# Where VectorE makes the low part of the first summed pair's columns

## What was changed

In the list of VectorE, `add_weights(1, 0)` and the transpose `turn_negated(2, 1)` leave `first_layer_work(1)` and stand between `x_lo` and `w_lo` of pair 2 (`PER_STEP[0]` is 2). VectorE's order was: transpose (2, 0), `add_columns(0, 1, 0)`, `add_weights(1, 0)`, transpose (2, 1), `x_lo(2)`, `w_lo(2)`. It becomes: transpose (2, 0), `add_columns(0, 1, 0)`, `x_lo(2)`, `add_weights(1, 0)`, transpose (2, 1), `w_lo(2)`. No instruction is added or removed, and the other engines' lists are the same.

```diff
@@ -872,8 +872,6 @@
             if j == 1:
                 turn_negated(2, 0)
                 add_columns(0, 1, 0)
-                add_weights(1, 0)
-                turn_negated(2, 1)
             elif j == 2:
                 add_columns(0, 1, 1)
                 add_weights(1, 1)
@@ -916,6 +914,10 @@
                     if not columns_first(layer, step):
                         w_lo(n, raw_of(layer, step, p), layer == 1)
                     x_lo(n, columns(layer, member, step, p))
+                    if n == PER_STEP[0]:
+
+                        add_weights(1, 0)
+                        turn_negated(2, 1)
                     if columns_first(layer, step):
                         w_lo(n, raw_of(layer, step, p), layer == 1)
                     if layer == 0:
```

## The program it belongs to

```
x_not = take(field_vectors, not_idx, axis=1)            # 2 of 8 fields; H = 1024
t     = tanh(relu(x_not @ Wn1 + bn1) @ Wn2 + bn2)       # layers 0 and 1
iv    = field_vectors.at[:, not_idx, :].set(t)
pair_fuse(pairs, W1, b1, W2, b2) = relu(concat(iv[a], iv[b]) @ W1 + b1) @ W2 + b2
result = (and_out.sum + or_out.sum + remaining fields) / count
```

## Baseline

| | |
|---|---|
| median time | 507.56 us |
| time of the profiled execution | 507.78 us |
| its span in the profile | 505.6 us |
| TensorE busy | 493.9 us (98%) |
| VectorE busy | 370.5 us (73%) |
| ScalarE busy | 224.0 us (44%) |
| granted TensorE clock, 14 to 40 us | 1.00 |
| TensorE busy from 14 to 40 us | 22.44 of 26.00 us |
| TensorE busy from 40 to 80 us | 39.52 of 40.00 us |
| TensorE busy from 80 to 200, 200 to 350, 350 to 480 us | 119.67, 150.00, 130.00 us |
| DMA rate from 14 to 40 us | 224 GB/s |
| matmul, mean of one | 389 ns busy, pipelined |

### Its profile

One profiled execution on the slowest core, in us unless ns is written; L12 is line 12 of the kernel. 1 busy time (PEld: TensorE's weight loads), 2 busy tenths in 40 slices (PEclk: granted clock), 3 DMA queues, 4 the chain that ended last, 5 costly groups with the idle time before them and its releaser, 6 DMA issues.

```text
span 505.6 us, 5942 instructions
## 1 busy us (share of the span) xinstructions
PE 493.9 (98%) x2134; PEld 400.7 (79%) x2134; DVE 370.5 (73%) x379; ACT 224.0 (44%) x265; POOL 73.9 (15%) x107
## 2 busy tenths in 40 slices
PE   8979999999999999999999999999999999999995
PEld 3667788888878888888888888888888888888884
DVE  4899989657689645665686769665787778886654
ACT  2345466655456635344554536423323263433430
POOL 6000001112000064995250000000000000000000
PEclk9999999999999999999999999999999999999998
DMA  7999207997621799797797326944233295233423
GB/s 158 226 225 214 55 25 175 274 236 131 158 84 41 179 228 220 114 150 111 169 228 185 83 84 133 195 112 105 83 106 102 84 217 157 83 93 116 113 55 83
DMA packets 73645, 70.69 MB, mean 140 GB/s; under 512 B 10592, under 2 KB 49552, under 8 KB 73616
## 3 DMA queue, kind: packets, MB, share of 16 engines
q1 hardware_dynamic: 65184, 57.17, 48.1%
q0 software_dynamic: 7680, 12.61, 15.2%
q10 hardware_dynamic: 752, 0.53, 0.4%
HBM read 68.19 MB, written 2.10 MB: 139 GB/s over the span
## 4 chain that ended last, share of the span: by engine, by line
PE 82%; DVE 8%; DMA 3%; SPq 3%; issue 1%; ACT 1%; DVEq 0%; ACTq 0%
PE acc L994 82%; DMA w_raw<-in_L_rec_Wn 2%; DVE x_lo L702 2%; SPq L287 1%; DVE tiles L659 1%; DMA tiles<-in_L_rec_Wn 1%; DVE w_lo L694 1%; SPq L255 1%; DVE w_lo L697 1%; SPq L125 1%; DVE tiles L972 1%; DVE tiles L968 1%; DVE tiles L748 0%; DVE tiles L752 0%; DVE tiles L728 0%
## 5 line engine op out<-in xcount | busy, mean ns | idle before, releaser
L994 PE MATMUL acc<-x_hi,w_hi 128*128 128x512 f32 x704 | 273.6, 390 | 4.3 <-DVE w_lo L697 2.7
L994 PE MATMUL acc<-x_lo,w_hi 128*128 128x512 f32 x704 | 274.0, 389 | 0.2 <-DVE x_lo L702 0.2
L994 PE MATMUL acc<-x_hi,w_lo 128*128 128x512 f32 x704 | 273.9, 389 | 0.0
L994 PEld LDWEIGHTS acc<-x_hi,w_hi 128*128 128x128 f32 x704 | 132.0, 188 | 35.3 <-issue 8.3
L994 PEld LDWEIGHTS acc<-x_lo,w_hi 128*128 128x128 f32 x704 | 132.1, 188 | 27.9 <-issue 0.6
L994 PEld LDWEIGHTS acc<-x_hi,w_lo 128*128 128x128 f32 x704 | 132.1, 188 | 27.5
L702 DVE TENSOR_TENSOR x_lo<-tiles,x_hi 128x1024 fp32r<-128x1024 f32 x68 | 82.9, 1219 | 23.1 <-ACT x_hi L555 20.0
L555 ACT CAST x_hi<-tiles 128x1024 fp32r<-128x1024 f32 (+1 forms) x68 | 71.3, 1049 | 57.7 <-PE acc L994 37.1
L549 ACT CAST w_hi<-w_raw 128x1024 fp32r<-128x1024 f32 x39 | 40.9, 1049 | 81.0 <-PE acc L994 78.9
L697 DVE TENSOR_TENSOR w_lo<-w_raw,w_hi 128x1024 fp32r<-128x1024 f32 x39 | 47.6, 1220 | 37.4 <-ACT w_hi L549 37.4
L547 ACT CAST w_hi<-w_raw 128x512 fp32r<-128x512 f32 x48 | 27.4, 619 | 55.9 <-PE acc L994 54.3
(11 more groups left out here) (68 smaller groups left out, 171.6 us busy)
## 6 DMA issues: line engine op xcount, KB each, us to landing
tiles<-in_r_field_vectors SPq DMA_DIRECT2D x48, 256.0 KB, 7.7
w_raw<-in_L_rec_Wo SPq DMA_DIRECT2D x64, 128.0 KB, 2.9
w_raw<-in_L_rec_Wa SPq DMA_DIRECT2D x60, 128.0 KB, 3.1
landing<-in_r_field_vectors SPq DMA_DIRECT2D x24, 256.0 KB, 5.5
w_raw<-in_L_rec_Wa POOLq DMA_DIRECT2D x48, 128.0 KB, 7.9
w_raw<-in_L_rec_Wa SPq DMA_DIRECT2D x8, 512.0 KB, 3.8
w_raw<-in_L_rec_Wo SPq DMA_DIRECT2D x8, 512.0 KB, 3.8
tiles<-in_L_rec_Wn SPq DMA_DIRECT2D x24, 128.0 KB, 6.8
```

The costliest lines, as they stand in the source:

```text
L994: return nc.tensor.matmul(banks[:, b, :], w[:, b * P:(b + 1) * P], x_tile, start=start, stop=stop, skip_group_check=True)
```

## Expected

The prediction took TensorE's wait in front of pair 2, set by VectorE's list behind the weight block's landing, as the bound. 507.56 minus 0.9 plus 0.1 was given as 506.75 us; it predicted 506.7, range 506.0 to 507.6.

## On the chip

Run time stayed within half a per cent, down by 0.21%.

| | before | after |
|---|---|---|
| median of 20 runs each | 508.13 us (507.08 to 509.41) | 506.93 us (506.3 to 508.3) |
| ratio after to before | | 0.9979, 95% interval 0.997 to 0.9988 |
| time of the profiled execution | 507.78 us | 507.32 us |
| its span | 505.6 us | 505.5 us |
| VectorE busy | 370.5 us | 370.6 us |

The ratio says that the kernel became faster by 0.21%, which is 1.07 us of 508.13, with an interval of 0.6 to 1.5 us; the two medians lie 1.20 us apart, inside the same interval. So the traces are read for where time goes, and the medians for how much it is.

The account below looks back on a forecast made before the run.

Parts of the forecast that it names:

- TensorE waits for w_lo, and that chain goes back to the weight block: In front of pair 2: TensorE idle 2.69 us until w_lo; VectorE idle 2.13 us until the weight block lands at 24.08.
- The sum follows x_lo and so starts 0.15 us late, near 24.2: VectorE, pair 2: x_lo starts near 23.1 in the idle time; the sum starts near 24.2 instead of 24.08.
- A gain of 0.9 us in front of pair 2, capped by w_hi: w_lo starts near 26.6 against 27.49; w_hi, ending about 26.55, also releases it, so a whole 1.1 us isn't won.
- The second weight block may not be there, 0.1 us: At 224 GB/s the next 1 MB lands near 28.8, when the second sum would start; 0.1 us added to the time.
- What is won reaches the end: After 40 us TensorE is nearly always busy at granted clock 1.00, so the gain in front of pair 2 remains.
- The sum of the terms: Whole kernel: 507.56 us minus 0.9, plus 0.1 for the second block, given as 506.75 us, 0.16% less.
- The way to a longer time: If the block lands by 22 us, the sum waits over 2 us for x_lo: about 507.9 us; slower: chance 0.03.

## Afterwards

### Why the prediction was right, and where a term was off

In what follows, the sum is VectorE's sum of pair 2's two weight blocks, the block is the weight block that it waited for, and the field's transpose is the last one ahead of the sum of pair 2's columns, which waits for input data. The change was timed and profiled twice; its first trace is the profile after, and the second was taken beside the other kernels.

The main cause of the gain is that x_lo of pair 2 ran in time in which VectorE had stood idle for its weight block. Before, VectorE waited 2.13 us at the head of its list for the landing, while x_lo, whose input had been there since 23.04, stood two places behind. The Trainium skill says of this ("PSUM — Partial Sum Buffer", section "Engine vs sequencer instructions") that the queues of ScalarE, VectorE and GpSimd are strictly first in, first out. By that rule a wait at the head holds all that is behind it, and the trace agrees: x_lo started only at 26.38, behind the sum and the transpose. With x_lo ahead, the stretch from the sum to w_lo fell from 3.41 to 2.33 us in both traces of the change.

The runs isolate this. Moving the transpose behind x_lo, with the sum left where it was and the idle time unfilled, took 507.64 us against 507.66 (ratio 1.0002). Putting only the transpose into the idle time, with x_lo left behind the sum, took 506.67 us (0.9983), about the same as the change run beside it, 506.89 us (0.9984).

Point by point:

- **TensorE waits for w_lo, and that chain goes back to the weight block.** Right for the kernel before. After the change the chain goes back to the field's landing: transpose, sum of columns, x_hi, x_lo, sum of weights. In all three traces of kernels with x_lo ahead of the sum, pair 2 starts 8.58 to 8.59 us behind that transpose, whether that started at 19.53, 19.65 or 20.05; before the change it was 9.51 us, and it was 9.48 us with the transpose moved behind x_lo and the idle time unfilled.
- **The sum follows x_lo and so starts 0.15 us late, near 24.2.** Right in size: counted from the field's transpose, the sum starts after 4.76 and 4.77 us in the two traces of the change and after 4.63 us before, 0.13 to 0.14 us more. Left out was that the sum then also inherits what the field's landing varies by: it started at 24.41 and 24.82, 0.33 and 0.74 us late, of which 0.2 and 0.6 us are the field's later landing.
- **A gain of 0.9 us in front of pair 2, capped by w_hi.** Right: 0.92 and 0.93 us, counted from the field's transpose. By the span's own clock pair 2 started 0.32 and 0.73 us earlier, as the field landed later in both traces. Whether the block was late with it there can't be read, since nothing waits for it; where its landing shows, it came 4.57 to 4.63 us behind the transpose. The cap is shown by the kernel with both operations in front of the sum: 506.62 us, no faster (0.9984), with VectorE idle for 1.11 us in front of w_lo until w_hi ended.
- **The second weight block may not be there, 0.1 us.** This term was too large: it measured nothing. The second sum starts at 29.43 and 29.02 in the traces of the change and at 28.70 with only the transpose moved, each time with no wait for a DMA. The landing near 28.8, worked out from the mean rate of 224 GB/s, was too late by at least 0.1 us.
- **What is won reaches the end.** Right, but not by way of a TensorE that is busy without a break from 40 us on. In the kernel before and in the first trace of the change, pairs 4, 5 and 6 still start just behind VectorE's low parts (40.62, 46.44 and 52.27 before, 40.29, 46.11 and 51.95 after), so there it is VectorE's list, moved forward as a whole, that carries the gain. In the second trace TensorE ran slowly in pair 2 and had no gap up to there: pair 4 started at 40.81, later than before, and pair 6 at 51.70, 0.57 us earlier. Near 107 us the chain of waits leaves TensorE for a landing of about 9.5 us, and it comes back only at 145 us, as read below.
- **The sum of the terms.** Forecast were 0.8 us less (0.9 in front of pair 2, less 0.1 for the second block) and a time of 506.7 us; the terms add up to 506.76 us. Measured were 1.07 us less (0.6 to 1.5) at 506.93 us, and 0.8 us less (0.0016 of 507.66; 0.4 to 1.3) when the same two kernels were timed again. The forecast gain lies within both intervals; the two measurements don't tell 0.8 from 1.0 us. That the time itself came out within 0.2 us is in part luck: the kernel before, taken as 507.56 us from three runs, had a median of 508.13 us over twenty, and the larger gain made up for most of that.
- **The way to a longer time** was that the block lands by 22 us and the sum then waits over 2 us for x_lo. Its condition wasn't met where it can be seen: in the three traces in which the sum waits for the block it landed at 24.08, 24.16 and 24.08. What x_lo costs the sum is the 0.13 to 0.14 us above, and it did not outweigh the operation saved.

Between pair 2 and the end the difference changes once more. The chain of waits in the kernel before, in order of time (start us, us, what):

```profile
107.03 1.06 ACT x_hi L555
...
110.90 9.61 DMA w_raw<-in_L_rec_Wn
...
120.53 1.15 ACT w_hi L547 x2
...
145.82 349.84 PE acc L994 x1542
```

The same stretch in the second trace of the change:

```profile
106.36 1.06 ACT x_hi L555
...
110.23 9.11 DMA w_raw<-in_L_rec_Wn
...
119.36 1.15 ACT w_hi L547 x2
...
144.72 349.82 PE acc L996 x1542
```

In layer 1 a weight block is added by DMA into its buffer as soon as VectorE's low part has read what was there, so the gain goes through this landing and isn't swallowed by it: 0.67 us at x_hi (107.03 to 106.36), 1.17 us at w_hi (120.53 to 119.36), as the landing itself took 9.11 in place of 9.61 us. From 145 us on TensorE runs without a break for 349.8 us in both, so that what is won by then, 1.10 us here (145.82 to 144.72), is won at the end. In six traces the landing took 9.11 to 9.71 us, with no visible relation to the order of VectorE's work (9.61 and 9.23 with the idle time unfilled, 9.71, 9.11, 9.64 and 9.50 with it filled). The first trace of the change had the latest field and the longest landing, and its last stretch starts at 145.69, only 0.13 us earlier than before. Single executions so differ by half a microsecond, as much as half the gain; only medians of many show it.

### What to carry to other kernels

Where an engine is idle at the head of its list for a landing, look down the list for an operation whose inputs are already there and put it ahead of the wait. It is worth its own pitch, the time from its start to the next one's (here 1.1 us), once, less what it delays the operation that waited (0.13 us for x_lo). The limit is what must follow the landing in any order: here the sum, then w_hi on ScalarE, then w_lo, which puts 2.33 us between the starts of the sum and of w_lo. The second operation moved this way gained nothing that could be measured. Then ask what the moved operation itself waits for, because that becomes the new start of the chain: the transpose, which waited for nothing of ScalarE's, left the sum at 24.08 in its trace, and x_lo made it follow the field's landing.

### What the runs showed of the hardware that was not expected

TensorE's granted clock, the clock that the chip lets it have as a share of full speed, fell by half for a few microseconds behind an idle stretch in four of the six traces: behind pair 0's wait in the first trace of the change (idle 2.30 us) and in the one with only the transpose moved ahead (2.06 us), behind pair 2's wait in the second trace of the change (1.82 us) and in the one with the transpose behind x_lo (2.66 us). In the kernel before it stayed at 1.00 behind 2.69 us, and with both operations ahead of the sum behind 1.77 us, so the length of the wait alone did not decide it; what did is open. Busy time by stretches of the first trace of the change (us, then busy time and instructions of PE, PEld, DVE, ACT, POOL, then granted clock, DMA share, GB/s):

```profile
14.00:16.00 2.00, 0.80 (x2) 0.70 (x3) 2.00 (x2) 1.95 (x2) 0.00 (x0) 0.84 1.23 212
16.00:18.00 2.00, 2.00 (x6) 1.56 (x5) 2.00 (x3) 1.08 (x2) 0.00 (x0) 0.50 1.22 218
18.00:20.00 2.00, 2.00 (x8) 1.60 (x8) 1.62 (x2) 0.00 (x0) 0.00 (x0) 0.81 1.12 229
```

And of the second:

```profile
28.00:30.00 2.00, 1.77 (x7) 1.48 (x8) 2.00 (x2) 0.86 (x1) 0.00 (x0) 0.85 1.22 213
30.00:32.00 2.00, 2.00 (x6) 1.54 (x5) 2.00 (x3) 1.92 (x3) 0.00 (x0) 0.50 1.23 217
32.00:34.00 2.00, 2.00 (x8) 1.60 (x7) 1.90 (x3) 1.08 (x1) 0.00 (x0) 0.80 1.13 227
```

0.50 is the level of 1.2 GHz, 1.00 that of 2.4 GHz. The Trainium skill ("TensorE: Matmul & The Clock Gate", section "What's actually happening") gives these two clocks for an idle and for a busy TensorE; the traces agree, with 0.50 and 1.00. The values between, as 0.80 from 32 to 34 us, belong to stretches with both: in that one the distance between matmul starts goes from 0.43 to 0.23 us. At the lower level a matmul started every 0.43 us (29.90, 30.32 and 30.75 in the second trace of the change) in place of 0.23, and eight of pair 0 took 3.62 us against 2.08 in the kernel before:

```profile
14.66 2.08 PE L994 MATMUL acc<-x_hi,w_hi 128*128 128x512 f32 x8 [0.80 <-ACT x_hi L555]
```

It cost little. In the first trace pair 2 was still released by w_lo, after an idle time of 0.70 us in place of 1.8. In the second the later pairs ran on without the gaps of 0.1 to 0.3 us that the kernel before has in front of pairs 4 to 6, and TensorE had made up for most of it by pair 6: that started at 51.70, where VectorE's low part, 0.73 us earlier than before (50.18 against 50.91), would have let it start at about 51.54, an estimate from the 52.27 of the kernel before. So the slow stretch cost some 0.16 us there. Where TensorE waits for another engine anyway, as here, most of a slower stretch is paid from that wait.
